# Context products of layer-0 cross attention: two slots in later steps, three between two stages

### What does this kernel compute?

```python
x = x + _L0_attn_ref(_layernorm(x), ...)
x = x + _L0_xattn_ref(_layernorm(x), ctx_1024, L0_xattn_Wq, L0_xattn_Wkv, L0_xattn_Wout)
x = x + _L0_ffn_ref(_layernorm(x), ...)          # an attention, then 8 experts
x = x + _L1_attn_ref(_layernorm(x), ...)
x = x + _L1_xattn_ref(_layernorm(x), ctx_1024, ctx_1024)
...
```

### Which lines change?

The product of slot 3 moves from step 0 to step 2, and that of slot 4 from step 1 to step 5; slot 2 stays in step -1. The products of slots 5 to 7 leave the steps. Their contexts are loaded during steps 5 and 6 into space that the steps no longer need, and their 36 matmuls are issued in five places: three before the last step's wait for `um_ready`, five and six around the output projection, and 22 after the matmuls of the feed-forward's normalisation. One ScalarE copy brings them to `GC`, and the load of the own context waits for them.

```diff
@@ -734,6 +734,34 @@
             for b in range(-1, B + 1):
                 step(b, 0 <= b < B, b < B - 1, b < B - 3)
 
+        G_SLOT = {-1: 2, 2: 3, 5: 4}
+        LATE_G = [(slot, j) for slot in (5, 6, 7) for j in range(KJ)]
+        LATE_CT = {5: R[0:KP, KJ * D:2 * KJ * D], 6: R[0:KP, 2 * KJ * D:3 * KJ * D], 7: R[0:KP, 0:KJ * D]}
+
+        def late_gram(pe, first, end):
+
+            for slot, j in LATE_G[first:end]:
+                if (slot, j) == LATE_G[0]:
+                    pe.wait_ge(sem("m_done"), 12 * B)
+                if j == 0:
+                    pe.wait_ge(sem(f"late_ctx{slot}"), 16)
+                part_ = LATE_CT[slot][:, j * D:(j + 1) * D]
+                last = mm(PS[:, 5, (slot - 5) * 128:(slot - 4) * 128], part_, part_, j == 0, j == KJ - 1)
+            if end == len(LATE_G):
+                last.then_inc(sem("late_g"), 1)
+
+        def load_late(sp, slot):
+
+            if slot == 5:
+                sp.wait_ge(sem("t_copied"), 3 * B)
+                sp.wait_ge(sem("k_out1"), 16 * 4)
+            elif slot == 6:
+                sp.wait_ge(sem("v_ready"), 3 * 7)
+            else:
+                sp.wait_ge(sem("g_ready"), 5)
+            sp.dma_start(LATE_CT[slot].rearrange("p (j d) -> p j d", j=KJ), ctx[slot].rearrange("(p j) d -> p j d", j=KJ)
+                         ).then_inc(sem(f"late_ctx{slot}"), 16)
+
         def lead0(b, late=None):
 
             plan = slots0(late)
@@ -786,13 +814,21 @@
                 if has_b:
                     if b < B - 4:
                         load_ctxt(sp, b + 4)
-                        load_ctx(sp, b + 4)
+                    if b == -1:
+                        load_ctx(sp, 3)
                     keep_keys(sp, b + 3)
 
                     need(sp, "s_ready", (b + 1) * KJ)
                     need(sp, "m_ready", 12 if b < 0 else 0)
                     stack_queries(b + 3)
                     stack_keys(sp, b + 3)
+                if b == 3:
+                    load_ctx(sp, 4)
+                if b == 5:
+                    load_late(sp, 5)
+                if b == 6:
+                    load_late(sp, 6)
+                    load_late(sp, 7)
                 if b in WIDE_LOADS:
                     load_wide(sp, b)
 
@@ -812,7 +848,7 @@
                 def short(kind, c):
                     n = bank0(kind, c)
                     if kind not in ("SH", "F"):
-                        prep_pe(pe, kind, b + 1 if kind == "V" else b + 3, c, n, read)
+                        prep_pe(pe, kind, {"V": b + 1, "G": G_SLOT.get(b)}.get(kind, b + 3), c, n, read)
                         return
                     need(pe, *read[n])
                     if kind == "SH":
@@ -820,6 +856,8 @@
                         mm(PS[:, n, :], SEL96[:, :], DG[:, 0:512]).then_inc(sem("sh_ready"), 1)
                         read[n] = "sh_copied", b + 2
                     else:
+                        if b == B:
+                            late_gram(pe, 0, 3)
                         pe.wait_ge(sem("um_ready"), b)
                         for half in range(2):
                             for k in range(2):
@@ -876,12 +914,14 @@
                         for c in maxima:
                             max_unit(c)
                     for kind, c in other:
-                        if {"V": has_c and has_d, "F": b > 0, "K": has_b, "R": has_b, "G": has_b, "SH": has_c}.get(kind, False):
+                        if {"V": has_c and has_d, "F": b > 0, "K": has_b, "R": has_b, "G": b in G_SLOT, "SH": has_c}.get(kind, False):
                             short(kind, c)
 
             steps0(step)
+            late_gram(pe, 3, 8)
             pe.wait_ge(sem("f_copied"), B)
             mm(bank(3), w("l0x_out"), AO[:, :, :]).then_inc(sem("x0_ends"), 1)
+            late_gram(pe, 8, 14)
 
         def x0_act(act):
             norm_act(act, "l0x", None, 1e-5)
@@ -905,8 +945,10 @@
                     for kind, c in other:
                         if kind == "V" and has_c and has_d:
                             prep_act(act, kind, b + 1, c, bank0(kind, c))
-                        if kind in ("H", "N") and has_b:
-                            prep_act(act, kind, b + 3, c, bank0("G" if kind == "N" else kind, c))
+                        if kind == "H" and has_b:
+                            prep_act(act, kind, b + 3, c, bank0(kind, c))
+                        if kind == "N" and b in G_SLOT:
+                            prep_act(act, kind, G_SLOT[b], c, bank0("G", c))
 
             steps0(step)
 
@@ -1187,6 +1229,7 @@
 
         def l0f_pe(pe):
             norm_pe(pe, "l0f", X, x_is(2))
+            late_gram(pe, 14, 36)
             normed(pe, "l0f")
             pe.wait_ge(sem("proj_split"), 6)
             pe.wait_ge(sem("l0f_low"), 1)
@@ -1195,6 +1238,8 @@
                 pe.wait_ge(sem("l0f_sq"), m + 1)
                 if m >= 2:
                     pe.wait_ge(sem("l0f_rs"), m - 1)
+                if m == 1:
+                    pe.wait_ge(sem("late_g_copied"), 1)
                 mm(bank(4 + m % 2), w("half"), RQ[:, m % 4, :]).then_inc(sem("l0f_ss"), 1)
 
             for m in range(16):
@@ -1273,6 +1318,9 @@
             norm_act(act, "l0f", X, 1e-5, again=1e-5)
             normed(act, "l0f")
             A.activation(ZH[:, 0, :], Z[:, :], ACT.Copy).then_inc(sem("l0f_high"), 1)
+            act.wait_ge(sem("late_g"), 1)
+            A.activation(GC[:, 5:8, :], PS[:, 5, 0:384].rearrange("p (a n) -> p a n", a=3), ACT.Copy
+                         ).then_inc(sem("late_g_copied"), 1)
 
             def inverse(m):
                 act.wait_ge(sem("l0f_ss"), m + 1)
@@ -2269,6 +2317,7 @@
             x0_sp(sp)
 
             sp.wait_ge(*x_is(2))
+            sp.wait_ge(sem("late_g"), 1)
             sp.dma_start(CXO, ctxt[0]).then_inc(sem("own_ctx_in"), 16)
 
             sp.wait_ge(sem("l0f_proj"), 1)
```

### What does the profiler show before the change?

The page is one execution under the profiler, slowest core; times in us unless marked ns, Lnnn a source line. Parts: engine busy times, 40 slices in busy tenths (PEclk is TensorE's granted clock), DMA queues, the critical chain, the costliest instruction groups (busy, mean ns, idle before and its releaser), DMA issues.

```text
span 693.6 us, 13850 instructions; the slowest of 8 cores (678.2 to 693.6 us)
## 1 busy us (share of the span) xinstructions
PE 576.3 (83%) x5839; PEld 374.7 (54%) x5839; DVE 371.0 (53%) x686; ACT 331.4 (48%) x629; POOL 181.8 (26%) x137
## 2 busy tenths in 40 slices
PE   4989997469989999985988779995587987899898
PEld 2344853246766776662356543443365566656555
DVE  2497334545735757613479722664565466483473
ACT  2221554024444455563967515885326452457463
POOL 1592343312443446802000010000035593000000
PEclk9987796558868889997999676996799896999999
DMA  8500148253766642701000010002611006900000
GB/s 243 189 31 1 51 130 155 46 167 119 199 191 219 174 137 59 220 15 44 0 2 2 1 32 0 1 0 88 245 45 44 1 1 81 102 1 2 1 2 3
DMA packets 15443, 52.85 MB, mean 76 GB/s; under 512 B 5660, under 2 KB 5916, under 8 KB 14102
## 3 DMA queue, kind: packets, MB, share of 16 engines
q1 hardware_dynamic: 15382, 51.97, 27.4%
HBM read 44.02 MB, written 7.94 MB: 75 GB/s over the span
## 4 chain that ended last, share of the span: by engine, by line
PE 54%; DVE 25%; DMA 8%; ACT 7%; issue 4%; POOL 1%; SPq 1%; DVEq 0%; ACTq 0%; POOLq 0%
PE PS L253 53%; DMA R<-ctx 4%; DVE MX L950 2%; DVE MX L2056 2%; DMA W<-small 2%; DMA q_halves<-QH 2%; ACT R L1281 1%; ACT R L1289 1%; ACT RS L316 1%; DVE WB L1040 1%; DVE KS L699 1%; DVE Z L352 1%; ACT RS L320 1%; DVE MM L1360 1%; DVE PX L529 1%
## 5 line engine op out<-in xcount | busy, mean ns | idle before, releaser
L950 DVE TENSOR_REDUCE MX<-PS 128x1 f32<-128x500 f32 x96 | 60.7, 673 | 44.7 <-PE PS L253 44.1
L253 PE MATMUL PS<-KS,QS 96*128 96x500 f16 (+1 forms) x120 | 47.1, 428 | 14.5 <-DMA QS<-q_halves 9.3
L253 PE MATMUL PS<-QS,WB 128*128 128x448 f16 (+1 forms) x240 | 48.9, 325 | 7.0 <-DVE QS L1343 7.0
L253 PEld LDWEIGHTS PS<-QS,KS 97*125 97x125 f16 x480 | 45.8, 147 | 12.8 <-issue 1.8
L709 POOL TENSOR_TENSOR KS<-KS 128x500 f32<-128x500 f32 x24 | 29.8, 1242 | 87.1 <-DVE KS L699 87.0
L253 PE MATMUL PS<-IDH 128*128 128x256 f16 x372 | 51.5, 281 | 0.0
L253 PE MATMUL PS<-QS,KS 97*125 97x112 f16 x480 | 50.6, 231 | 0.8 <-ACT QS L898 0.7
L253 PE MATMUL PS<-KS 56*64 56x56 f32 (+3 forms) x616 | 34.0, 246 | 14.6 <-DVE KS L1595 7.0
L1761 POOL TENSOR_SCALAR WB<-WB 128x512 f32<-128x512 f32 x8 | 12.9, 1618 | 118.4 <-ACT DG L1749 92.3
L253 PEld LDWEIGHTS PS<-KS 64*64 64x64 f32 (+3 forms) x616 | 31.4, 158 | 22.0 <-DVE KS L1595 7.7
L253 PEld LDWEIGHTS PS<-QS,WB 128*128 128x128 f16 (+1 forms) x240 | 24.6, 124 | 30.8 <-issue 19.8
(11 more groups left out here) (365 smaller groups left out, 1223.7 us busy)
## 6 DMA issues: line engine op xcount, KB each, us to landing
KS<-k_halves SPq DMA_DIRECT2D x26, 375.0 KB, 6.4
k_halves<-R SPq DMA_DIRECT2D x10, 750.0 KB, 4.1
R<-ctxt SPq DMA_DIRECT2D x9, 750.0 KB, 10.1
R<-ctx SPq DMA_DIRECT2D x8, 750.0 KB
WB<-big SPq DMA_DIRECT2D x4, 1024.0 KB, 14.9
WB<-big SPq DMA_DIRECT2D x2, 1536.0 KB, 9.7
W<-small SPq DMA_DIRECT2D x1, 2276.5 KB, 12.3
WB<-k_halves SPq DMA_DIRECT2D x6, 375.0 KB, 6.2
```

What stands on the lines that cost most here:

```text
L253: return PE.matmul(out_, l, r, start=start, stop=stop, skip_group_check=skip)
L950: V.tensor_reduce(MX[:, u1, c:c + 1], PS[:, MAX_BANKS[c % len(MAX_BANKS)], 0:500], AX.X, ALU.max).then_inc(sem("m_done"), 1)
```

### How long did it take before?

| | before |
|---|---|
| time, median (range) | 690.95 us (688.49 to 691.24) |
| profiled execution, its own time | 695.37 us |
| its span on the slowest core (core 0) | 693.6 us |
| spans of the other cores | 678.2 to 685.2 us |
| TensorE matmul busy | 576.3 us (83%) |
| VectorE / ScalarE / GpSimd busy | 371.0 / 331.4 / 181.8 us |
| chain that ended last: TensorE / VectorE / DMA / ScalarE | 54% / 25% / 8% / 7% |
| of it: waits that end with a load of context (`R<-ctx`) | 4% |

### What did the forecast say?

TensorE was taken to bound the layer-0 cross-attention steps. Savings of 8.4 + 7 + 3.9 us less 2.9 us gave 16.4 us off, with no net change from the late products: 674.5 us, range 667 to 683.

### Did it help?

New time over old: 0.9847, so faster.

The changed kernel takes 681.18 us (median of 6 runs, 677.17 to 689.99) beside 689.87 us for the kernel before (688.49 to 691.85). The ratio is 0.9847 with a 95% interval of 0.9804 to 0.9891: 1.5% faster, some 10.5 us. (Two of the six runs, 688.86 and 689.99 us, had the cores of one die at a lower clock and are not in the ratio.) The profiled execution took 682.18 us, its slowest core 680.4 us; the other cores lie between 661.1 and 679.4 us, against 678.2 to 685.2 us before.

What follows compares the result with a forecast made beforehand.

Steps and rivals of the forecast that it cites:

- Steps 0 to 5: Layer-0 cross attention: moved products and context waits were to take 16.4 us off in all.
- Step 0: Layer-0 cross attention: loses its products at the low clock and a 3.32 us context wait, 7 us off.
- Step 2: Layer-0 cross attention: keeps products, of a slot loaded long before; loses a 2.93 us wait and about 1 us of low clock.
- Steps 1, 3 and 4: Layer-0 cross attention: each loses its products, 2.8 us off and not 3.2, because VectorE's maxima then bind.
- The price of three products: TensorE in the cross-attention steps: a group of three holds it 0.80 us, so one slot's four groups cost 3.2 us.
- the maxima of VectorE: In steps 1, 3 and 4: twelve at 0.673 us, 8.1 us of VectorE, bind once the products are gone.
- Step 5: Layer-0 cross attention: takes up a slot's products and gets 2.9 us longer.
- TensorE as the limit of the steps: Layer-0 cross attention: TensorE bounds a step of about 23 us, busy for 22.98 of 23.00 us.
- The late products: Slots 5 to 7 after the steps: 9.6 us at full clock, filling idle gaps of TensorE; no net change.
- The slower case: Steps stay as long, held by loads; late products run at low clock: 8 us more, 702 us; chance of slower 0.05.

### Why the prediction's gain came, and why it was 6 us short

The time was forecast at 674.5 us, within 667 to 683; it is 681.2 us. The kernel got 1.5% faster, some 10.5 us, where 2.4% and 16.4 us were expected.

**The main cause of the outcome.** Steps 0 to 5 of layer-0 cross attention lost products together with the waits for their context: 16.7 us less on core 2, whose clock stayed up. On the four slowest cores 7 to 9 us were given back in steps 6 and 7 (15.2 and 8.5 us before the change, 18.7 and 13.4 us after it on the slowest), because the contexts of slots 5 to 7 are now loaded there beside 2.25 MB of expert weights: TensorE stood without instructions for 1.4 to 2.4 us on all eight cores, and on those four the granted clock then fell to 0.50 for 15 to 20 us. Each stall ended 1.3 to 1.5 us after a 16 KB packet of instructions had arrived. With the weights loaded after the steps instead, and nothing else changed, that packet arrived 2.9 to 3.7 us ahead of the same matmul, the stalls were gone, the clock was 1.00 in steps 6 and 7, these took 15.2 and 8.5 us again on the slowest core, and the kernel took 674.7 us beside 681.1 us on the same chip (four runs of each, 671.4 to 678.5 and 676.2 to 688.4, so the times alone would be weak evidence). With the weights one step later it took 673.7 us on another chip, where the kernel before took 688.1.

**Steps 0 to 5, predicted at 16.4 us.** The sum held (16.7 us on core 2), but by luck, as two misses of about 3 us cancel. Step 0 was put at 7 us and gave 4.2; its wait for context was read as 3.32 us on the slowest core of the kernel before and is 1.98 us on core 2. Step 2 was put at 3.9 us and gave 7.5, as its wait for context was read on the slowest core of the kernel before (2.93 us), while six of the eight waited 5.2 to 5.8 us there. Steps 1, 3 and 4 were put at 2.8 us each and gave 2.1 to 2.5. The price of three products, 0.80 us, was read where the slowest core ran at a granted clock of 0.81; on core 2 at 1.00 they hold TensorE for 0.67 us, so that the products of one slot cost 2.7 us and not 3.2. That the maxima of VectorE would take part of this back was right: TensorE waits for them 0.6 us in each of steps 1 and 3 after the change, against 0.2 before. Step 5, which takes up the products of a slot, was to lose 2.9 us and lost 1.8.

**TensorE as the limit of the steps.** The prediction counted the products as TensorE time and the waits as a separate term. They are not separate: with eleven of twelve matmuls of every product cut, but the loads and waits left as they were, the kernel took 687.2 us, 0.9984 of the time before (0.9952 to 1.0016). The wait for context in step 2 grew from 5.8 to 9.2 us on the same core and took the gain. The products' time came back only because the change moved the loads that held them.

**The late products, predicted at no net change.** Here a step failed, in two terms, in opposite directions. The stretch up to the feed-forward's first projection shrank by 2.7 us on core 2, and that is luck. The gap of 7 us into which 22 of the products were put had been stretched by GpSimd splitting the own context while VectorE scaled the normalised input: two instructions took 4.24 us there and 0.69 us without. Only four of the eight cores had this overlap, core 2 among them. The change ends it unasked, because the load of the own context now waits for the late products; with that load alone moved in the kernel before, the kernel took 686.8 us, 3.8 us less. Against that kernel the late products are not free: the stretch takes 12.6 us with them at full clock, and 10.2 us on five of that kernel's cores without, 2.4 us more, and on core 7, which never had the overlap, it grew from 10.7 to 12.6 us. Besides, the prediction priced the late products as matmuls only, and their loads at nothing. Those loads are the failed term: put alone into the kernel before, with every product in its old place, they made it 0.46% slower (0.18 to 0.74%) and brought a stall of 1.2 to 2.0 us on all eight cores.

**The slower case, 702 us.** It took the steps to stay as long, held by loads, and the late products to run at the low clock. The first did not happen. The second did on some cores: on core 0 the clock was at 0.50 until about 303 us and the end of the stage won nothing.

The Trainium skill, "Runtime: NRT & Kernel Launch", section "Instruction fetch mechanics", says that an engine refills its instruction memory in blocks over a DMA queue of its own, and that the cost of crossing a block is mostly hidden. The first part agrees with this trace, where TensorE goes on after a packet of 16 KB from an instruction queue, between the same two instructions on seven cores of the changed kernel; the second does not hold here, with 2.36 us seen on core 0.

What stays open: why the clock falls on some cores after a stall and not on others (with the weights one step later one core kept it after 1.41 us and another lost it after 0.85 us; the changed kernel kept it on a core after 1.80 us and lost it after 1.69 us in another execution), and why the fall lasted 15 to 20 us in the changed kernel but less than 4 us with the late loads alone.

### What carries over to other kernels?

Work moved into a gap brings its loads along: look at what else is queued on the DMA engines at the place where they are issued, and hold back a large load that has time (here 2.25 MB, first read some 80 us after its issue). A matmul that sits behind a wait for data is worth its time only if the wait goes with it; take the work out alone and see whether anything comes back. Note the granted clock of the row from which a price is read (here 0.80 us at 0.81, 0.67 us at 1.00). Read the slowest core's rows beside another core's: a wait and a clock on one of eight can be its own.

### What did the runs show of the hardware?

TensorE's instruction stream can starve behind large transfers. With the DMA engines 0.93 to 0.94 busy from 266 to 279 us it stood for 2.36 us with no semaphore to wait for; with a share of 0.27 to 0.33 in the same stretch it did not stand at all. Its instructions come in packets of 16 KB: where such a packet arrived 2.9 to 3.7 us ahead of a matmul there was no wait, and in the stalls of the changed kernel the matmul started 1.3 to 1.5 us behind it.

A stall can cost more than its length: after 1.81 to 2.36 us without instructions the granted clock of four cores went from 1.00 to 0.50, and the step behind it took 13.2 to 13.7 us instead of 8.5. After 1.44 to 1.80 us on the other four that step took 8.5 us.

Two VectorE instructions that take 0.69 us together elsewhere took 4.24 us beside two of GpSimd (1.43 and 3.02 us), and ended 0.13 us after the second of these. The Trainium skill, "SBUF — State Buffer", section "SBUF: two separate sides", calls the pair of ports that the two engines share an exclusive lock, held for a whole instruction; this trace agrees, with VectorE held until 322.04 us and GpSimd done at 321.91 us.
